# Attention's gate and residual: in the output weights and on TensorE, or on VectorE over the finished output

## The chip, the cores and the metric

The kernel runs on all 8 cores of one Trainium2 chip. Each core has TensorE (matrix products into PSUM), VectorE, ScalarE and GpSimd (element-wise work) and SyncE, which here issues the DMAs. They run their own instruction streams and wait for one another on semaphores. The metric is the device time of one launch in microseconds, that of the slowest core.

## What is computed

One transformer layer with adaptive layer norm: attention, then a mixture of experts, each with a gate and a residual.

```
mod = (silu(c) @ wmod).reshape(batch, 6, 1, dim)       # sa, ca, ga, sb, cb, gb
ga = sign(ga) * max(|ga|, 0.25)                        # gb the same
h = layernorm(x) * (1 + ca) + sa
x = x + ga * attention(h, Wqkv, Wout)                  # 16 heads of 128; softmax in fp32
h = layernorm(x) * (1 + cb) + sb
x = x + gb * experts(h)                                # 64 experts, top 8, width 96
```

There are 2 x 512 tokens of width 256, all in float32. The gate ga is one number per output column (and batch), the same for every token. So `ga * (o @ Wout)` can be had in two ways: with the columns of Wout multiplied by ga ahead of the product, or with its result multiplied by ga.

## The kernel before

Every core takes 128 tokens, and the 512 tokens of their batch as keys. The program is written as one stream for each engine, with waits on named semaphores; the order within a stream is the order of the code.

The 16 heads are done in 4 groups (HG) of 4 (GH). For a group g, TensorE makes the queries (`query`), the queries times the key weights (`query_key`), the scores against the normalised tokens (`scores`), transposes the probabilities (`transpose_probs`, L913), multiplies them by the normalised tokens (`mixing`, L932 to L939), then by the value weights (`value`, L955; `last_value`, L971, for the last group in two halves), and by the output weights (`output`, L983 and L987). Products that need float32 accuracy are made from pairs of fp32r tiles, a high part that ScalarE rounds and a low part that VectorE or GpSimd gets by subtraction: three products for each such pair.

For the output, the tile `wvo` holds a group's value weights and output weights. GpSimd multiplies the output weights by the gates in place (`scale_output`, L366), ScalarE makes their high part (`output_high`, L468), GpSimd the low part (`output_low`, L373). All output products of all groups add up in one PSUM bank, `out_bank`. What they add to is the core's own x: `residual` (L995) puts it there as identity times x, in full float32, ahead of group 0's value product. So `out_bank` ends as x + ga * attention, with no further work.

ScalarE's stream around group 0's end is: exponentials, query copy, two expert conversions (`high`, L488), `output_high(0)`, `mix_copy(0)` (L459, the second half of the mixing product into SBUF), the high part of the heads' output, and so on. VectorE copies the other half (L646). `value(0)` on TensorE takes the two halves in turn, and waits for each copy.

GpSimd's stream is: low parts for the tokens, the normalising of probabilities for groups 0 and 1 (L357), then scale and low part for groups 0 and 1, and from there on low parts of early expert weights, probabilities, scale and low part for groups 2 and 3. The gates come from `gate_rows` on TensorE into `out_bank` early on; VectorE copies them (L662, `rows_copied`) and clamps them in four steps among group 0's work (L669 to L677, `gates_done`).

After the last output product TensorE computes the second shift and scale columns (L841) and the second gate's rows (L848), then transposes the normalised tile xn2 (L1060). In the meantime VectorE takes statistics of `out_bank` (L592, L597, L600), GpSimd the reciprocal root (L383), VectorE copies `out_bank` to x1 (L758) and normalises (L605). From the transposes ScalarE and VectorE make the input of the experts in high and low parts (L558, L765, L770). The expert loop on TensorE then runs 16 groups of 4 experts, with the router's product `route` (L1068), which overwrites `out_bank`, in its first pass. At the end VectorE makes `moe_gated` (L821) and y = moe_gated + x1 (L824).

Of the kernel before, what the change touches and what calls it, by code (L numbers as in the profile page):

```python
# [7 lines left out]
ALU = mybir.AluOpType  # L8
# [6 lines left out]
P = 128  # L15
BANK = 512
BATCH, SEQ, DIM = 2, 512, 256
# [4 lines left out]
KT = SEQ // P  # L22
GH = 4
# [24 lines left out]
def build_program():  # L48
    nc = bass.Bass("TRN2", target_bir_lowering=False)
# [16 lines left out]
    with ctx:  # L66
        def sem(name):
            return ctx.enter_context(nc.semaphore(name))
# [8 lines left out]
        x_own = sb(ctx, "x_own", [P, DIM])  # L77
        ident = sb(ctx, "ident", [P, P])
# [4 lines left out]
        gates = sb(ctx, "gates", [P, 2, DIM])  # L83
# [56 lines left out]
        x1 = sb(ctx, "x1", [P, DIM])  # L140
# [22 lines left out]
        out_bank = bank[7]  # L163
# [28 lines left out]
        v_ready, o_hi_done, o_lo_done, o_done = sem("v_ready"), sem("o_hi_done"), sem("o_lo_done"), sem("o_done")  # L192
        wo_hi_done, wo_lo_done = sem("wo_hi_done"), sem("wo_lo_done")
        v_half_ready, o_half_hi_done, o_half_lo_done = sem("v_half_ready"), sem("o_half_hi_done"), sem("o_half_lo_done")
        wo_scaled, x1_done, xt2_act_ready = sem("wo_scaled"), sem("x1_done"), sem("xt2_act_ready")
        xt2_dve_ready, h2_done, h2_hi_done, h2_lo_done = sem("xt2_dve_ready"), sem("h2_done"), sem("h2_hi_done"), sem("h2_lo_done")
        logits_ready, top8_done, shifted_done, struck_done = sem("logits_ready"), sem("top8_done"), sem("shifted_done"), sem("struck_done")
        expd_done, kept_done, kept_inv_done = sem("expd_done"), sem("kept_done"), sem("kept_inv_done")
# [41 lines left out]
        def wo_of(g):  # L240
            return wvo[g % 2][:, 1, :]
# [110 lines left out]
        def _(pool):  # L352
# [4 lines left out]
                nc.gpsimd.tensor_tensor(probs[g % 2][:, j, :], probs[g % 2][:, j, :],  # L357
                                        row_inv[:, col:col + 1].broadcast_to([P, SEQ]), ALU.mult).then_inc(norm_done, 1)

            def scale_output(g):  # L360

                if g == 0:
                    pool.wait_ge(gates_done, 1)
                pool.wait_ge(wvo_loaded[g % 2], 16 * (g // 2 + 1))
                wo = wo_of(g).rearrange("p (j d) -> p j d", d=DIM)
                nc.gpsimd.tensor_tensor(wo, wo, gates[:, 0:1, :].broadcast_to([P, GH, DIM]), ALU.mult).then_inc(wo_scaled, 1)  # L366

            def output_low(g):
                if g >= 2:
# [30 lines left out]
                for j in range(GH):  # L400
                    normalise(g, j)
            for g in range(2):
                scale_output(g)
                output_low(g)
            for g in range(2, HG):
                for part in range(PAIRED):
                    low(g - 2, part, early_lo_done)
                if g == HG - 1:
                    output_low(g - 1)
                for j in range(GH):  # L410
                    normalise(g, j)
                scale_output(g)
            low(2, GATE, early_lo_done)
            output_low(HG - 1)
            low(2, UP, early_lo_done)
# [5 lines left out]
        def _(act):  # L421
# [39 lines left out]

            def output_high(g):

                act.wait_ge(wo_scaled, g + 1)
                if g >= 2:

                    act.wait_ge(o_done, g - 1)
                nc.scalar.activation(wo_hi[g % 2], wo_of(g), ACT.Copy).then_inc(wo_hi_done, 1)  # L468
# [120 lines left out]
        def _(dve):  # L589
            def token_stats(t0, t1, src_of):  # L590
                for t in range(t0, t1):
                    nc.vector.bn_stats(bn[:, t, :], src_of(t)).then_inc(stats_done, 1)  # L592
# [160 lines left out]


            dve.wait_ge(o_done, HG)
            token_stats(KT, KT + 1, lambda t: out_bank[:, 0:DIM])
            token_variance(KT, KT + 1, 3)
            nc.vector.tensor_copy(x1[:], out_bank[:, 0:DIM]).then_inc(x1_done, 1)  # L758
            dve.wait_ge(x1_done, 1)
            normalise(KT, KT + 1, 3, lambda t: x1[:], lambda t: xn2[:])  # L760
            columns(head_bank[:, 0:2 * DC * 2], cols_b, cols_b_ready, cols_b_copied, cols_b_done)
            dve.wait_ge(cols_b_done, 1)
# [64 lines left out]
        def _(pe):  # L827
# [147 lines left out]
            def output(g, heads, hi_done, lo_done, count, stop=False):  # L975

                for j in heads:
                    q, cols = slice(j * P, (j + 1) * P), slice(j * DIM, (j + 1) * DIM)
                    if j == heads[0]:
                        pe.wait_ge(wo_lo_done, g + 1)  # L980
                        pe.wait_ge(hi_done, count)
                    for weights in (wo_hi[g % 2], wo_lo[g % 2]):
                        nc.tensor.matmul(out_bank[:, 0:DIM], o_hi[:, q], weights[:, cols], start=False, stop=False)  # L983
                pe.wait_ge(lo_done, count)
                for j in heads:
                    q, cols = slice(j * P, (j + 1) * P), slice(j * DIM, (j + 1) * DIM)
                    last = nc.tensor.matmul(out_bank[:, 0:DIM], o_lo[:, q], wo_hi[g % 2][:, cols], start=False,  # L987
                                            stop=(stop and j == heads[-1]))
                if heads[-1] == GH - 1:
                    last.then_inc(o_done, 1)  # L990

            def residual():

                pe.wait_ge(rows_copied, 1)
                nc.tensor.matmul(out_bank[:, 0:DIM], ident[:], x_own[:], start=True, stop=False)  # L995

            pe.wait_ge(zeros_ready, 1)
# [23 lines left out]
            for g in range(HG - 2):  # L1023
                for j in range(GH):
                    transpose_probs(g, j)
                    scores(g + 1, j)
                query(g + 2)
                mixing(g)

                if g == 0:  # L1030
                    residual()
                else:
                    output(g - 1, LATE_HEADS, o_hi_done, o_lo_done, g)
                value(g)
                query_key(g + 2)
                output(g, EARLY_HEADS, o_hi_done, o_lo_done, g + 1)
# [134 lines left out]
```

## Time and profile before

| | |
|---|---|
| median of 3 runs | 168.54 us (168.0, 168.54, 168.99) |
| the profiled execution | 169.56 us, of which the span of its slowest core is 168.0 us |
| spans of the eight cores | 164.6 to 168.0 us |
| TensorE matmul / weight load busy | 154.7 us / 139.4 us |
| VectorE busy | 86.5 us in 208 instructions |
| ScalarE busy | 82.9 us in 150 instructions |
| GpSimd busy | 56.4 us in 44 instructions |
| HBM read | 29.56 MB |

The page is one profiled execution, on the slowest of its cores. A timeline row gives start and duration in microseconds, engine, line, operation and tiles; several like instructions may stand in one row. What stands in brackets is how long the engine was idle ahead of it and what ended that. TensorE's float32 products show as two records each. Ends of matmuls are modelled, starts are not.

### The profile page before, as it was taken

To read this page: it belongs to the slowest core of one execution; us is meant where nothing else is said; L and a number is where in the kernel's file an instruction comes from. 1 tells how busy PE (TensorE), PEld (TensorE's weight loads), DVE (VectorE), ACT (ScalarE), POOL (GpSimd) and SP (SyncE) were. 2 spreads that over 40 slices of the span, in tenths; PEclk is the share of its full clock that TensorE was granted. 3 is DMA by queue.
4 is the path that set the end of the run, shared out by engine and by line. 5 is a ranking of instruction groups with operands and counts; after the bars stand their busy time and mean duration, and the time that the engine had idled before them with its cause. 6 is when DMAs were issued, how large, how long until landed. Compare 5 with 4: busy or idle time off the path is not lost.

```text
span 168.0 us, 3082 instructions; the slowest of 8 cores (164.6 to 168.0 us)
## 1 busy us (share of the span) xinstructions
PE 154.7 (92%) x904; PEld 139.4 (83%) x904; DVE 86.5 (51%) x208; ACT 82.9 (49%) x150; POOL 56.4 (34%) x44
## 2 busy tenths in 40 slices
PE   6406999999999999999999999999999999999992
PEld 6305998788879888998889897989999999999981
DVE  0016373479404662068417127799977888422312
ACT  0031176747645764366739025697666655232220
POOL 1012035544768899935794931000000000000000
PEclk9965699999999999999999999999999999999998
DMA  1999999950004416059999999759994330000000
GB/s 15 40 312 341 334 329 310 338 218 2 4 0 138 205 35 252 0 139 300 314 270 333 357 333 357 290 129 330 315 392 154 96 99 0 0 0 0 4 0 31
DMA packets 8048, 29.89 MB, mean 178 GB/s; under 512 B 992, under 2 KB 1504, under 8 KB 7520
## 3 DMA queue, kind: packets, MB, share of 16 engines
q1 hardware_dynamic: 8032, 29.69, 55.2%
q8 instruction: 8, 0.13, 0.3%
q14 instruction: 8, 0.07, 0.1%
HBM read 29.56 MB, written 0.13 MB: 177 GB/s over the span
## 4 chain that ended last, share of the span: by engine, by line
PE 80%; DMA 6%; DVE 3%; issue 3%; ACT 2%; POOL 2%; SPq 0%; DVEq 0%; ACTq 0%; POOLq 0%
PE bank L1110 12%; PE bank L1083 7%; PE bank L1092 7%; PE bank L1084 7%; DMA wmod_scale_a<-scale_a 6%; PE bank L913 4%; PE bank L865 4%; PE bank L830 4%; PE bank L832 4%; PE bank L831 4%; PE bank L1103 3%; PE bank L932 3%; PE bank L939 3%; PE bank L933 3%; PE bank L881 3%
## 5 line engine op out<-in xcount | busy, mean ns | idle before, releaser
L488 ACT ACTIVATE we_hi<-raw 128x768 fp32r<-128x768 f32 x32 | 25.2, 844 | 1.3 <-PE bank L987 1.3
L1083 PE MATMUL bank<-we_hi,h_hi 128*128 128x384 f32 x64 | 25.1, 392 | 0.4 <-ACT h_hi L558 0.4
L804 DVE SCALAR_TENSOR_TENSOR hidden<-bank,kept,silu_g 128x96 f32<-128x96 f32 x64 | 16.0, 312 | 15.6 <-PE bank L1092 15.5
L1110 PE MATMUL bank<-down_w,hidden_t 128*128 128x256 f32 x96 | 23.2, 379 | 0.0
L791 DVE TENSOR_TENSOR we_lo<-raw,we_hi 128x768 fp32r<-128x768 f32 x24 | 21.9, 954 | 0.0
L1084 PE MATMUL bank<-we_lo,h_hi 128*128 128x384 f32 x64 | 21.5, 336 | 0.0
L569 ACT ACTIVATE hidden_t<-bank 128x384 f32<-128x384 f32 x16 | 7.9, 491 | 25.0 <-PE bank L1103 25.0
L357 POOL TENSOR_TENSOR probs<-probs,row_inv 128x512 f32<-128x512 f32 x16 | 16.5, 1042 | 10.5 <-DVE row_inv L634 10.4
L1110 PEld LDWEIGHTS bank<-down_w,hidden_t 128*128 128x128 f32 x96 | 17.8, 190 | 1.7
L1092 PE MATMUL bank<-we_hi,h_lo 128*128 128x384 f32 x64 | 16.4, 338 | 0.0
L443 ACT ACTIVATE probs<-bank,neg_max 128x512 f32<-128x512 f32 x16 | 11.0, 685 | 7.6 <-DVE neg_max L629 7.6
L638 DVE TENSOR_TENSOR pt_lo<-bank,pt_hi 128x512 fp32r<-128x512 f32 x16 | 10.7, 687 | 7.6 <-ACT pt_hi L451 7.6
L378 POOL TENSOR_TENSOR we_lo<-raw,we_hi 128x768 fp32r<-128x768 f32 x8 | 14.5, 1836 | 0.0
L830 PE MATMUL bank<-h_hi,qk_hi 128*128 128x512 f32 x32 | 13.7, 429 | 0.0
L932 PE MATMUL bank<-pt_hi,xn_hi 128*128 128x512 f32 x32 | 12.9, 403 | 0.0
L1083 PEld LDWEIGHTS bank<-we_hi,h_hi 128*128 128x128 f32 x64 | 12.1, 189 | 1.0 <-issue 0.6
L832 PE MATMUL bank<-h_hi,qk_lo 128*128 128x512 f32 x32 | 12.6, 395 | 0.0
L933 PE MATMUL bank<-pt_hi,xn_lo 128*128 128x512 f32 x32 | 12.6, 394 | 0.0
L831 PE MATMUL bank<-h_lo,qk_hi 128*128 128x512 f32 x32 | 12.5, 392 | 0.0
L1084 PEld LDWEIGHTS bank<-we_lo,h_hi 128*128 128x128 f32 x64 | 12.1, 189 | 0.3
L629 DVE TENSOR_REDUCE neg_max<-bank 128x1 f32<-128x512 f32 x16 | 11.0, 687 | 2.6 <-PE bank L832 2.6
L1092 PEld LDWEIGHTS bank<-we_hi,h_lo 128*128 128x128 f32 x64 | 11.5, 188 | 0.0
(124 smaller groups left out, 275.6 us busy)
## 6 DMA issues: line engine op xcount, KB each, us to landing
raw<-experts SPq DMA_DIRECT2D x16, 768.0 KB, 11.2
down_w<-experts SPq DMA_DIRECT2D x16, 384.0 KB, 8.0
wqk<-wqk SPq DMA_DIRECT2D x8, 512.0 KB, 10.8
wvo<-wvo SPq DMA_DIRECT2D x4, 1024.0 KB, 12.1
wmod_b<-wmod SPq DMA_DIRECT2D x1, 768.0 KB, 14.8
x_rest<-x SPq DMA_DIRECT2D x1, 384.0 KB, 11.1
wmod_scale_a<-scale_a SPq DMA_DIRECT2D x1, 256.0 KB, 10.6
wmod_shift_a<-wmod SPq DMA_DIRECT2D x1, 256.0 KB, 10.9
```

Source lines behind the costliest of these rows:

```text
L357: nc.gpsimd.tensor_tensor(probs[g % 2][:, j, :], probs[g % 2][:, j, :], row_inv[:, col:col + 1].broadcast_to([P, SEQ]), ALU.mult).then_inc ...
L488: nc.scalar.activation(we_hi[n % SPLIT][:, part, :], raw[raw_place(n)][:, part, :], ACT.Copy).then_inc(we_hi_done[part], 1)
L791: nc.vector.tensor_tensor(we_lo[n % SPLIT][:, part, :], raw[raw_place(n)][:, part, :], we_hi[n % SPLIT][:, part, :].bitcast(F32), ALU.subt ...
L830: nc.tensor.matmul(dst, hi, moving_hi, start=start, stop=False)
L831: nc.tensor.matmul(dst, hi, moving_lo, start=False, stop=False)
L832: return nc.tensor.matmul(dst, lo, moving_hi, start=False, stop=stop)
L932: nc.tensor.matmul(wide_bank[c][:], xn_hi[:, k, d], hi, start=(k == 0), stop=False)
L933: nc.tensor.matmul(wide_bank[c][:], xn_lo[:, k, d], hi, start=False, stop=False)
L1083: nc.tensor.matmul(bank_cols, h2_hi[:, c, :], we_hi[n % SPLIT][:, part, cols], start=(c == 0), stop=False)
L1084: nc.tensor.matmul(bank_cols, h2_hi[:, c, :], we_lo[n % SPLIT][:, part, cols], start=False, stop=False)
L1092: last = nc.tensor.matmul(bank_cols, h2_lo[:, c, :], we_hi[n % SPLIT][:, part, cols], start=False, stop=(c == DC - 1))
L1110: last = nc.tensor.matmul(down_bank[:, 0:DIM], hidden_t[n % 2][:, k, :], down_w[n % DOWNS][:, k * DIM:(k + 1) * DIM], start=(n == 0 and k ...
```

## The change

GpSimd's `scale_output` is gone; ScalarE's `output_high` waits for the transfer of the weights instead of for the scaling. TensorE's `residual` is gone; the first output product of group 0 starts the sum in `out_bank`, and waits ahead of that for VectorE's copy of the gate rows, which lie in the same bank. When `out_bank` is finished, VectorE multiplies it by the gates into xn2, adds x_own to get x1, and takes the statistics from x1. The copy of `out_bank` to x1 is gone. xn2 is overwritten by the normalised tile afterwards, as before.

```diff
--- before.py
+++ after.py
@@ -192,7 +192,7 @@
         v_ready, o_hi_done, o_lo_done, o_done = sem("v_ready"), sem("o_hi_done"), sem("o_lo_done"), sem("o_done")
         wo_hi_done, wo_lo_done = sem("wo_hi_done"), sem("wo_lo_done")
         v_half_ready, o_half_hi_done, o_half_lo_done = sem("v_half_ready"), sem("o_half_hi_done"), sem("o_half_lo_done")
-        wo_scaled, x1_done, xt2_act_ready = sem("wo_scaled"), sem("x1_done"), sem("xt2_act_ready")
+        out_gated, x1_done, xt2_act_ready = sem("out_gated"), sem("x1_done"), sem("xt2_act_ready")
         xt2_dve_ready, h2_done, h2_hi_done, h2_lo_done = sem("xt2_dve_ready"), sem("h2_done"), sem("h2_hi_done"), sem("h2_lo_done")
         logits_ready, top8_done, shifted_done, struck_done = sem("logits_ready"), sem("top8_done"), sem("shifted_done"), sem("struck_done")
         expd_done, kept_done, kept_inv_done = sem("expd_done"), sem("kept_done"), sem("kept_inv_done")
@@ -357,13 +357,6 @@
                 nc.gpsimd.tensor_tensor(probs[g % 2][:, j, :], probs[g % 2][:, j, :],
                                         row_inv[:, col:col + 1].broadcast_to([P, SEQ]), ALU.mult).then_inc(norm_done, 1)
 
-            def scale_output(g):
-
-                if g == 0:
-                    pool.wait_ge(gates_done, 1)
-                pool.wait_ge(wvo_loaded[g % 2], 16 * (g // 2 + 1))
-                wo = wo_of(g).rearrange("p (j d) -> p j d", d=DIM)
-                nc.gpsimd.tensor_tensor(wo, wo, gates[:, 0:1, :].broadcast_to([P, GH, DIM]), ALU.mult).then_inc(wo_scaled, 1)
 
             def output_low(g):
                 if g >= 2:
@@ -400,7 +393,6 @@
                 for j in range(GH):
                     normalise(g, j)
             for g in range(2):
-                scale_output(g)
                 output_low(g)
             for g in range(2, HG):
                 for part in range(PAIRED):
@@ -409,7 +401,6 @@
                     output_low(g - 1)
                 for j in range(GH):
                     normalise(g, j)
-                scale_output(g)
             low(2, GATE, early_lo_done)
             output_low(HG - 1)
             low(2, UP, early_lo_done)
@@ -461,7 +452,7 @@
 
             def output_high(g):
 
-                act.wait_ge(wo_scaled, g + 1)
+                act.wait_ge(wvo_loaded[g % 2], 16 * (g // 2 + 1))
                 if g >= 2:
 
                     act.wait_ge(o_done, g - 1)
@@ -753,10 +744,13 @@
 
 
             dve.wait_ge(o_done, HG)
-            token_stats(KT, KT + 1, lambda t: out_bank[:, 0:DIM])
+            dve.wait_ge(gates_done, 1)
+            nc.vector.tensor_tensor(xn2[:], out_bank[:, 0:DIM], gates[:, 0, :], ALU.mult).then_inc(out_gated, 1)
+            dve.wait_ge(out_gated, 1)
+            nc.vector.tensor_tensor(x1[:], xn2[:], x_own[:], ALU.add).then_inc(x1_done, 1)
+            dve.wait_ge(x1_done, 1)
+            token_stats(KT, KT + 1, lambda t: x1[:])
             token_variance(KT, KT + 1, 3)
-            nc.vector.tensor_copy(x1[:], out_bank[:, 0:DIM]).then_inc(x1_done, 1)
-            dve.wait_ge(x1_done, 1)
             normalise(KT, KT + 1, 3, lambda t: x1[:], lambda t: xn2[:])
             columns(head_bank[:, 0:2 * DC * 2], cols_b, cols_b_ready, cols_b_copied, cols_b_done)
             dve.wait_ge(cols_b_done, 1)
@@ -979,8 +973,12 @@
                     if j == heads[0]:
                         pe.wait_ge(wo_lo_done, g + 1)
                         pe.wait_ge(hi_done, count)
-                    for weights in (wo_hi[g % 2], wo_lo[g % 2]):
-                        nc.tensor.matmul(out_bank[:, 0:DIM], o_hi[:, q], weights[:, cols], start=False, stop=False)
+                        if g == 0 and j == 0:
+
+                            pe.wait_ge(rows_copied, 1)
+                    for half, weights in enumerate((wo_hi[g % 2], wo_lo[g % 2])):
+                        nc.tensor.matmul(out_bank[:, 0:DIM], o_hi[:, q], weights[:, cols], start=(g == 0 and j == 0 and half == 0),
+                                         stop=False)
                 pe.wait_ge(lo_done, count)
                 for j in heads:
                     q, cols = slice(j * P, (j + 1) * P), slice(j * DIM, (j + 1) * DIM)
@@ -988,12 +986,6 @@
                                             stop=(stop and j == heads[-1]))
                 if heads[-1] == GH - 1:
                     last.then_inc(o_done, 1)
-
-            def residual():
-
-                pe.wait_ge(rows_copied, 1)
-                nc.tensor.matmul(out_bank[:, 0:DIM], ident[:], x_own[:], start=True, stop=False)
-
 
 
             pe.wait_ge(zeros_ready, 1)
@@ -1027,9 +1019,7 @@
                 query(g + 2)
                 mixing(g)
 
-                if g == 0:
-                    residual()
-                else:
+                if g > 0:
                     output(g - 1, LATE_HEADS, o_hi_done, o_lo_done, g)
                 value(g)
                 query_key(g + 2)
```

## Rows read from the trace of the kernel before

**Rows 1.** The page, its head and its sections 1 and 2 (tenths of full clock)

```profile
span 168.0 us, 3082 instructions; the slowest of 8 cores (164.6 to 168.0 us)
...
PE 154.7 (92%) x904; PEld 139.4 (83%) x904; DVE 86.5 (51%) x208; ACT 82.9 (49%) x150; POOL 56.4 (34%) x44
...
PEclk9965699999999999999999999999999999999998
```

**Rows 2.** What TensorE waited for: total us, times, longest us

```profile
PE bank L1006 <- DVE xn L605: 7.8, 1, 7.8
...
PE bank L955 <- ACT mix L459: 0.3, 1, 0.3
```

**Rows 3.** GpSimd's line 366: count, min/median/max ns, first and last start

```profile
L366 POOL TENSOR_TENSOR wvo<-wvo,gates x4: 2387/2390/2391, 45.5 to 83.9; 128x1024 f32<-128x1024 f32 x4
```

**Rows 4.** The chain that ended last, 40 to 52 us: start, us, what

```profile
45.51 2.40 POOL wvo L366
```

**Rows 5.** Timeline 67 to 73 us, TensorE and then ScalarE: start, us, what, [idle before]

```profile
68.35 0.28 PE L983 MATMUL bank<-we_hi 128*128 128x256 f32 x1
...
68.70 2.02 PE L955 MATMUL bank<-mix,wvo 128*128 128x128 f32 x16
70.55 1.95 PE L881 MATMUL bank<-q_t,wqk 128*128 128x128 f32 x16
...
68.67 0.78 ACT L459 ACTIVATE mix<-bank,cols_a 128x512 f32<-128x512 f32 x1 [3.54 <-PE bank L939]
```

**Rows 6.** Timeline of the first value product, TensorE

```profile
48.13 0.59 PE L995 MATMUL bank<-x_own,ident 128*128 128x256 f32 x2
...
48.56 1.05 PE L955 MATMUL bank<-mix,wvo 128*128 128x128 f32 x8
...
49.87 1.13 PE L955 MATMUL bank<-mix,wvo 128*128 128x128 f32 x8 [0.25 <-ACT mix L459]
```

**Rows 7.** Timeline, ScalarE, 45 to 50 us

```profile
45.22 0.84 ACT L488 ACTIVATE we_hi<-raw 128x768 fp32r<-128x768 f32 x1
48.00 1.06 ACT L468 ACTIVATE we_hi<-wvo 128x1024 fp32r<-128x1024 f32 x1 [1.94 <-POOL wvo L366]
48.96 0.76 ACT L459 ACTIVATE mix<-bank,cols_a 128x512 f32<-128x512 f32 x1
```

**Rows 8.** Timeline, 100.8 to 103 us, VectorE and GpSimd

```profile
100.84 0.43 DVE L592 BATCH_NORM_STATS2 bn<-bank 128x6 f32<-128x256 f32 x1 [0.73 <-PE bank L987]
...
101.37 0.18 DVE L597 BATCH_NORM_AGGREGATE mean_var<-bn 128x2 f32<-128x6 f32 x1
...
101.73 0.41 DVE L758 COPY x<-bank 128x256 f32<-128x256 f32 x1
101.96 0.55 POOL L383 TENSOR_TENSOR rstd<-var_eps,minus_half 128x1 f32<-128x1 f32 x1 [3.66 <-DVE var_eps L600]
...
102.61 0.41 DVE L605 TENSOR_SCALAR xn<-x,mean_var,rstd 128x256 f32<-128x256 f32 x1 [0.47 <-POOL rstd L383]
```

**Rows 9.** The same stretch, TensorE's weight loads

```profile
103.14 0.44 PEld L1060 LDWEIGHTS bank<-ident,xn 128*128 128x128 f32 x4 [0.16 <-issue]
```

**Rows 10.** Timeline, VectorE, operations like those added

```profile
13.73 1.07 DVE L592 BATCH_NORM_STATS2 bn<-x_rest 128x6 f32<-128x256 f32 x3
...
98.79 0.42 DVE L657 TENSOR_TENSOR we_lo<-bank,we_hi 128x256 fp32r<-128x256 f32 x1 [4.35 <-ACT we_hi L481]
...
164.92 0.48 DVE L821 SCALAR_TENSOR_TENSOR moe_gated<-bank,kept_inv,gates 128x256 f32<-128x256 f32 x1 [4.74 <-PE bank L1110]
165.51 0.42 DVE L824 TENSOR_TENSOR y_sb<-moe_gated,x 128x256 f32<-128x256 f32 x1
```

**Rows 11.** Timeline of core 5, TensorE's first transposes

```profile
9.98 0.66 PE L1006 MATMUL bank<-ident,xn 128*128 128x128 f32 x2 [3.90 <-DVE xn L605]
```

**Rows 12.** Core 5 by windows: stretch, busy by engine, granted clock, DMA share, GB/s

```profile
10.00:12.00 2.00, 1.20 (x5) 0.84 (x5) 1.52 (x7) 0.51 (x2) 0.12 (x1) 0.50 0.93 250
12.00:16.00 4.00, 4.00 (x15) 3.64 (x16) 1.53 (x5) 0.46 (x1) 0.73 (x1) 0.50 1.00 319
```

## The prediction

> **What bounds the kernel now.** I read the profile from the outside in. First the page's head and engine totals: TensorE is busy 154.7 of 168.0 us, every other engine about half or less, and the cores' spans run from 164.6 to 168.0 us [rows 1]. Next the list of what TensorE waited for. On the slowest core it names 7.8 us ahead of the attention, which the change doesn't touch, and inside the attention a wait of 0.3 us for ScalarE's mix copy [rows 2]. So between about 14 us and the end there is hardly any wait to win back. GpSimd is busy 56.4 us, and all of that except what holds up TensorE is free. A change can help here in two ways: fewer TensorE columns, or the removal of one of those few short stops. It can hurt wherever it makes another engine late in front of TensorE.
>
> The profiled execution took 169.56 us: a span of 168.0 and 1.56 around it. That is 1.02 above the median of 168.54, and I assume the difference the change makes is the same in both. The spread of the three runs is 168.0 to 168.99.
>
> **What is removed: four products on GpSimd, 2.39 us each** [rows 3]. The question is who waits for them. The first held up ScalarE's conversion by 1.9 us [rows 7], the second by less, the third and fourth nobody. For the second I count nothing: after that conversion TensorE has no wait listed, since it is working through the transposes and scores of the next group. For the low parts that GpSimd computes later, and for the transfers that SyncE issues behind them, I count nothing either, since no wait on them stands in TensorE's list. This cover is TensorE's own queue of work, and it costs nothing unless one of those waits was about to appear; removing work from GpSimd only moves it away.
>
> The first product is on the chain that ended last: 2.40 us of GpSimd from 45.51 [rows 4], then ScalarE's conversion L468, then ScalarE's mix copy L459, then TensorE's value product L955. It doesn't follow that 2.4 us come back, because the mix copy has a second input, the mixing product. In the next group of heads the TensorE instruction behind that product starts at 68.35 and ScalarE's mix copy at 68.67, 0.32 later, with ScalarE idle and waiting for it [rows 5]; the group after that shows the same distance. In the first group TensorE's next instruction, the residual product L995, starts at 48.13 [rows 6], so the mix copy could start at 48.13 + 0.32 = 48.45 instead of 48.96. The conversion L468 (1.06 us) then goes into ScalarE's gap after 45.22 + 0.84 = 46.06 [rows 7] and ends near 47.1, well before 48.45. With 0.77 us for the copy (0.76 here, 0.78 in later groups) it ends at 49.22; the value product's second half started 0.15 after the copy's end (48.96 + 0.76 = 49.72, against 49.87 [rows 6, 7]), so it now starts at 49.37. That is 0.50 us earlier than 49.87.
>
> **What is removed: the residual product, two TensorE records.** It holds 48.13 to 48.56, 0.43 us [rows 6]. Is it on top of the 0.50? No. Without it, the value product's first half runs from 48.13. Sixteen such records take 70.55 - 68.70 = 1.85 us [rows 5], so eight take 0.93, and the first half is through at 49.06. It then stands until 49.37, the time at which ScalarE is ready. The residual product filled a hole that is there anyway; only 0.50 comes back for the two removals together. The bounds: nothing, if the mix copy starts as late as before; and 0.81 if it starts in time, which is the 0.43 and today's stop (48.56 + 0.93 = 49.49 to 49.87, so 0.38). I take 0.50, the value by the 0.32 of the like place.
>
> The new wait of the first output product is on the gate rows' copy L662, which lies ahead of the clamped gates that GpSimd reads at 45.51 [rows 4]. The product comes behind the value product and is never held by it: nothing. The start flag moves and costs nothing.
>
> **What is added: two VectorE operations ahead of the second layer norm.** After the last output product, TensorE does the shift/scale columns L841 and the gate rows L848, and then transposes the normalised tile (L1060). Meanwhile VectorE, GpSimd and VectorE again make that tile: statistics 100.84, aggregate 101.37, GpSimd's power 101.96, normalise 102.61 to 103.02 [rows 8]; the first weight load of the transposes is at 103.14, after 0.16 us without one [rows 9]: VectorE's chain already ends last, by a little. Whatever is put ahead of the statistics goes straight to the span; there is no cover. The copy to x1 (L758) that is removed ran from 101.73 to 102.14 beside GpSimd's power [rows 8], so its removal gives nothing.
>
> The product reads PSUM and SBUF, 128x256, as L657 does in 0.42 us; the sum reads SBUF twice, like L824 in 0.42 with GpSimd idle [rows 10]. Each is followed by an operation that waits for it. From L821's end (164.92 + 0.48) to L824 is 0.11 us, from the statistics' end (100.84 + 0.43) to the aggregate 0.10 [rows 8, 10]. So each adds 0.42 + 0.10 = 0.52, together +1.04, which I take. From above: both as dear as L821, 0.48 + 0.10 each, 1.16. From below: as if no operation waited for the one ahead, at the pace of three statistics in a row, 1.07 / 3 = 0.36 each [rows 10], 0.71. The true value is near the upper end, as the waits are in the code.
>
> Behind TensorE's transposes, columns copy, first hidden products, router and first expert product all wait for them, and shift with them. SyncE's expert loads don't wait on this chain, so TensorE meets data that is at least as ready as before. At the very end nothing changes: y is still made by L821 and L824.
>
> Sum: -0.50 + 1.04 = +0.54 us. Profiled execution 169.56 + 0.54 = 170.1; median 168.54 + 0.54 = 169.1.
>
> **A rule beside the rows.** The Trainium skill (VectorE: DVE Perf Modes, "The DRAIN you can't avoid") says that a semaphore between VectorE operations costs nothing extra, since the next one waits for the pipeline to empty in either case. The rows differ: 0.36 us an operation where nothing is waited for, 0.53 and 0.59 from start to start where the next waits [rows 8, 10]. By that rule the sum would be that of rival 2.
>
> **Rivals.**
> 1. *Nothing comes back at the value product (slower).* ScalarE's mix copy starts near 48.96 as before, because the mixing product, and not GpSimd's scaling, decides it there. For it: TensorE's list puts only 0.3 us down to that copy [rows 2], and the matmul ends on which I lean are modelled. Against it: the 0.32 of the later group, and ScalarE's conversion ending just ahead of 48.96. Price: the whole +1.04, 169.6. The result is beyond 0.5% as soon as less than 0.20 us comes back.
> 2. *The addition is cheap or partly hidden.* VectorE's operations overlap as unwaited ones do: 0.71 - 0.50 = +0.21, 168.8; with the full 0.81 back, -0.10, 168.4. For it: the three statistics in a row. Against it: L821 to L824.
> 3. *TensorE's clock falls after the longer stop.* The stop ahead of L1060 grows from 0.16 to 1.2 us. With today's stop the granted clock is full (2.4 GHz) there, as nearly everywhere behind the start [rows 1]. On core 5, where TensorE was idle for 3.9 us in the start [rows 11], it was then 0.50 (1.2 GHz) from 10 to 16 us [rows 12]. Such a stretch of 6 us loses half of itself, 3.0 us: 172.1. Against it: no fall anywhere after a stop as short as 1.2 us. The Trainium skill (TensorE: Matmul & The Clock Gate, section on the HAM clock gate) has idleness as the cause of such a fall.
> 4. *The start decides.* The spans differ by up to 3.4 us between cores [rows 1], and core 5 shows how: idle time and clock in the start differ. The slowest core's draw can hide a difference of half a microsecond: anything from 168.1 to 170.2.
>
> **How the numbers follow.** About 0.5% (0.84 us, so below 167.7 or above 169.4) is what a measurement of this kernel can tell from no change. Forecast 0.66 (of it same 0.54, slower 0.11, faster 0.01, by the spread of runs); rival 1 0.13 (slower 0.10, same 0.03); rival 2 0.10 (same 0.09, faster 0.01); rival 3 0.04, slower; rival 4 0.07 (faster 0.04, slower 0.03). Together: faster 0.06, same 0.66, slower 0.28. The range: the bounds of the sum are -0.10 (0.71 - 0.81) and +1.16 (1.16 - 0), so 168.4 to 169.7; with the spread of the runs, some 0.3 down and 0.5 up, 168.1 to 170.2.
>
> **What would show it.** In the profile of the changed kernel: ScalarE's conversion L468 of the first group follows the expert conversions without a wait; its mix copy starts 0.32 after TensorE's next instruction; TensorE still stops some 0.3 us inside the value product, with no residual product ahead of it. VectorE shows product, sum and statistics at 0.52 us from start to start, and TensorE stands 1.2 us ahead of L1060. GpSimd's busy time falls by 4 x 2.39 = 9.6 us, and nothing else moves. The prediction is wrong if the mix copy isn't earlier, if VectorE's added pair takes less than 0.8 us, or if a new wait stands in the expert loop.

## The result and the profile after

The changed kernel takes 171.74 us (median of 6 runs, 170.84 to 172.31) against 168.76 for the kernel before (6 runs): a ratio of 1.0149, 95% interval 1.0114 to 1.0184 (an estimate of its own, not the quotient of the two medians). It is slower by some 3 us, where 0.5 was forecast. In some executions below, cores of one die are disturbed, with a granted clock of 0.79 to 0.92 and times of 179 us and more: three of six of b_stop3 and one of twelve of b_dvescale, which are left out, and two of the kernel before; the ratios leave these out and six more, five of them with second falls, so that they understate the falls a little.

The page of the changed kernel, head and sections 1 and 2, beside [rows 1]:

```profile
span 170.7 us, 3072 instructions; the slowest of 8 cores (166.0 to 170.7 us)
...
PE 157.8 (92%) x902; PEld 142.6 (84%) x902; DVE 87.2 (51%) x209; ACT 83.1 (49%) x150; POOL 47.0 (28%) x40
...
PEclk9955599999999999999999996599999999999999
```

GpSimd has lost 9.4 of its 56.4 us and four instructions, as expected. TensorE has two records less (902 for 904) and yet 3.1 us more of busy time. The row of its granted clock says where: besides the dip in the start, which the kernel before has too, there is a second one, slices 25 and 26 of 40, behind the attention. The list of cores shows that it isn't the whole chip:

```profile
core 0: 169.0 us, clock 0.950
core 1: 166.0 us, clock 1.000
core 2: 166.5 us, clock 0.969
core 3: 167.8 us, clock 0.967
core 4: 166.1 us, clock 1.000
core 5: 170.7 us, clock 0.940
core 6: 169.3 us, clock 0.950
core 7: 167.1 us, clock 0.967
```

Cores 1 and 4 kept the full clock (2.4 GHz) throughout. A mean of 0.966 to 0.979 is here a core that fell for a while in the start. Cores 0, 5 and 6 fell a second time, and they are the three slowest. Core 5 in windows (stretch, its length, busy time by engine with instructions, granted clock, DMA share, GB/s):

```profile
102.00:103.00 1.00, 0.78 (x4) 0.35 (x2) 0.22 (x2) 0.00 (x0) 0.53 (x1) 1.00 1.01 362
103.00:104.00 1.00, 0.31 (x2) 0.34 (x3) 0.66 (x3) 0.00 (x0) 0.02 (x1) 0.73 0.96 399
104.00:109.00 5.00, 4.94 (x18) 4.57 (x17) 2.84 (x13) 1.84 (x4) 0.00 (x0) 0.50 0.31 120
...
110.00:111.00 1.00, 1.00 (x7) 1.00 (x6) 1.00 (x3) 1.00 (x3) 0.00 (x0) 0.86 0.00 0
111.00:120.00 9.00, 9.00 (x55) 8.74 (x55) 9.00 (x22) 7.24 (x13) 0.00 (x0) 1.00 0.79 241
```

and core 1 in one of the same stretches:

```profile
104.00:109.00 5.00, 4.96 (x30) 4.67 (x29) 4.64 (x14) 4.60 (x8) 0.00 (x0) 1.00 0.20 41
```

Between 103 and 111 us core 5 ran at 0.50 (1.2 GHz) for 0.27 / 0.5 = 0.54 us of the first window, all of the six microseconds to 110, and 0.28 of the last: 6.8 us, over the start of the expert loop. What precedes it is the stop that the change lengthened. VectorE of core 5, and TensorE's weight loads behind it, beside [rows 8, 9]:

```profile
100.30 0.42 DVE L748 TENSOR_TENSOR xn<-bank,gates 128x256 f32<-128x256 f32 x1 [0.79 <-PE bank L985]
100.83 0.42 DVE L750 TENSOR_TENSOR x<-xn,x_own 128x256 f32<-128x256 f32 x1
101.36 0.43 DVE L583 BATCH_NORM_STATS2 bn<-x 128x6 f32<-128x256 f32 x1
...
103.13 0.41 DVE L596 TENSOR_SCALAR xn<-x,mean_var,rstd 128x256 f32<-128x256 f32 x1 [0.80 <-POOL rstd L376]
...
103.66 0.71 PEld L1050 LDWEIGHTS bank<-ident,xn 128*128 128x128 f32 x4 [1.28 <-issue]
```

Product, sum and statistics start 0.53 us apart. TensorE has no weight load for 1.28 us ahead of L1050, where it was 0.16. Its list of waits has a line that wasn't there:

```profile
PE bank L1050 <- DVE xn L596: 0.9, 1, 0.9
```

The other end of the change, group 0's value product, on ScalarE and TensorE beside [rows 6, 7]:

```profile
44.38 1.58 ACT L479 ACTIVATE we_hi<-raw 128x768 fp32r<-128x768 f32 x2
45.85 1.06 ACT L459 ACTIVATE we_hi<-wvo 128x1024 fp32r<-128x1024 f32 x1
48.32 0.78 ACT L450 ACTIVATE mix<-bank,cols_a 128x512 f32<-128x512 f32 x1 [1.41 <-PE bank L933]
...
48.06 2.31 PE L949 MATMUL bank<-mix,wvo 128*128 128x128 f32 x16
50.21 1.06 PE L875 MATMUL bank<-q_t,wqk 128*128 128x128 f32 x8
```

The conversion L459 now follows the expert conversions at once, and the mix copy L450 starts at 48.32 behind 1.41 us of idleness, 0.26 after TensorE's next instruction. From TensorE's next instruction behind the mixing product to the start of L875 it is 50.21 - 48.06 = 2.15 us. In the kernel before it was 2.70, from 48.13 [rows 6] to

```profile
50.83 1.95 PE L881 MATMUL bank<-q_t,wqk 128*128 128x128 f32 x16
```

A measure without the luck of the start. The slowest core's time holds what its loads and its clock did in the first 20 us. The time from the first transposes of probabilities (around 31 us) to the core's end doesn't. For core 3 of the kernel before the transposes stand at

```profile
30.90 0.63 PE L913 MATMUL bank<-ident,probs 128*128 128x128 f32 x4 [0.23 <-DVE qk_lo L623]
```

and its span is 165.5, so 134.6 us. Over all eight cores of that profile it is 134.5 to 134.6. For cores 1 and 5 of the changed kernel:

```profile
30.89 0.63 PE L907 MATMUL bank<-ident,probs 128*128 128x128 f32 x4 [0.21 <-DVE qk_lo L614]
...
33.34 0.63 PE L907 MATMUL bank<-ident,probs 128*128 128x128 f32 x4 [0.22 <-DVE qk_lo L614]
```

Core 1: 166.0 - 30.89 = 135.1, and so for all five cores that didn't fall a second time (135.08 to 135.14). Core 5: 170.7 - 33.34 = 137.4; cores 0 and 6: 137.1 and 137.2. So the work of the change costs +0.55 us, and the second fall 2.0 to 2.3 on top for the core that has it. This stretch is called the tail below.

### The profile page after: what moved, and what is told of

Same layout as the page of the kernel before. It is cut to its first block, busy times and chain, and to the rows that moved or that the text cites. A ratio compares the mean times of both kernels' runs of the same rounds, so it can differ in the third digit from the quotient of the medians.

```text
span 170.7 us, 3072 instructions; the slowest of 8 cores (166.0 to 170.7 us)
## 1 busy us (share of the span) xinstructions
PE 157.8 (92%) x902; PEld 142.6 (84%) x902; DVE 87.2 (51%) x209; ACT 83.1 (49%) x150; POOL 47.0 (28%) x40
## 4 chain that ended last, share of the span: by engine, by line
PE 80%; DMA 7%; DVE 4%; issue 3%; ACT 2%; SPq 2%; POOLq 0%; DVEq 0%; ACTq 0%
PE bank L1100 12%; PE bank L1073 7%; PE bank L1082 7%; PE bank L1074 7%; DMA wqk<-wqk 7%; PE bank L927 4%; PE bank L933 4%; PE bank L926 4%; PE bank L859 4%; PE bank L907 4%; PE bank L824 4%; PE bank L826 4%; PE bank L825 3%; PE bank L949 3%; PE bank L1093 3%
## 5 line engine op out<-in xcount | busy, mean ns | idle before, releaser
L1073 PE MATMUL bank<-we_hi,h_hi 128*128 128x384 f32 x64 | 26.1, 407 | 0.1
L1074 PE MATMUL bank<-we_lo,h_hi 128*128 128x384 f32 x64 | 22.4, 350 | 0.0
L1082 PE MATMUL bank<-we_hi,h_lo 128*128 128x384 f32 x64 | 17.1, 350 | 0.0
L1073 PEld LDWEIGHTS bank<-we_hi,h_hi 128*128 128x128 f32 x64 | 12.9, 201 | 0.7 <-issue 0.4
L1074 PEld LDWEIGHTS bank<-we_lo,h_hi 128*128 128x128 f32 x64 | 12.8, 200 | 0.3
L1082 PEld LDWEIGHTS bank<-we_hi,h_lo 128*128 128x128 f32 x64 | 12.0, 197 | 0.0
```

Source lines behind the costliest of these rows:

```text
L1073: nc.tensor.matmul(bank_cols, h2_hi[:, c, :], we_hi[n % SPLIT][:, part, cols], start=(c == 0), stop=False)
L1074: nc.tensor.matmul(bank_cols, h2_hi[:, c, :], we_lo[n % SPLIT][:, part, cols], start=False, stop=False)
L1082: last = nc.tensor.matmul(bank_cols, h2_lo[:, c, :], we_hi[n % SPLIT][:, part, cols], start=False, stop=(c == DC - 1))
```

## The experiments

Each was compared with the kernel before on the same chip. There were three chips: one for b_removed, b_stop1, b_stop2 and a_fill (the kernel before had a median of 168.97 us there), one for after2, a_waitfirst, b_stop3 and b_stop2w (168.84), one for a_pad05, b_pad29, b_dvescale and b_noresid (169.10).

"Fell again" counts cores with a mean granted clock of 0.952 or less. For the kernel before they are the cores of its 65 undisturbed executions beside the other runs. The count is a lower bound. A second fall on a core without one in the start gives 0.98 and escapes it, as core 2 of a_waitfirst's profile (169.9 us). Going by 0.98 together with a span of 169 us or more, there are two such cores each in the changed kernel, after2 and a_pad05, three in a_waitfirst, and none in b_stop1, b_stop2, b_stop2w, a_fill, b_removed and b_noresid. The count misses also a second fall that is shorter, or that follows a short one in the start: five of the six in b_stop3's profile. The diffs below are excerpts, and `...` marks a gap.

| kernel | median us | ratio (95%) | tail, us | fell again |
|---|---|---|---|---|
| before | 168.76 | 1 | 134.5 to 134.6 | 0 of 520 |
| changed | 171.74 | 1.0149 (1.0114 to 1.0184) | 135.1; fallen 137.1 to 137.4 | 11 of 48 |
| b_removed | 168.01 | 0.9939 (0.9907 to 0.9971) | 134.0 to 134.1 | 0 of 40 |
| b_noresid | 168.97 | 1.0004 (0.9973 to 1.0035) | 134.5 to 134.7 | 0 of 80 |
| b_stop1 | 169.39 | 1.0026 (1.0003 to 1.005) | 135.0 to 135.2 | 0 of 80 |
| b_stop2 | 170.50 | 1.0089 (1.0053 to 1.0124) | 135.6 to 135.7 | 0 of 40 |
| a_fill | 169.30 | 1.0007 (0.9979 to 1.0034) | 135.1 to 135.2 | 0 of 80 |
| after2 (changed, again) | 170.65 | 1.0075 (1.0037 to 1.0114) | 135.1 to 135.2 | 11 of 96 |
| a_waitfirst | 171.28 | 1.0127 (1.0086 to 1.0167) | 135.0 to 135.1; fallen 137.0 to 137.1 | 5 of 48 |
| b_stop2w | 169.84 | 1.0053 (1.003 to 1.0076) | 135.6 to 135.7 | 0 of 64 |
| b_stop3 | 171.57 | 1.0141 (1.01 to 1.0182) | 136.2; fallen 137.2 to 138.6 | 1 of 24 by the count; 6 of the 8 profiled |
| a_pad05 | 170.43 | 1.0086 (1.0051 to 1.0121) | 135.8 to 135.9 | 2 of 80 |
| b_pad29 | 174.25 | 1.0245 (1.0184 to 1.0307) | 138.4 to 138.5; fallen 140.4 | 7 of 48 |
| b_dvescale | 168.31 | 0.9959 (0.9934 to 0.9983) | 134.0 to 134.1 | 0 of 88 |

### Is it the stop?

The theory was that the longer stop lets the clock fall (rival 3 of the prediction); against it stood that something in the removals costs time, and the clock is by chance.

**b_removed**: the removals alone, so that gate and residual are missing from the attention's result. An excerpt, against the kernel before (the new start flag and its wait are in it, as in the changed kernel):

```diff
-                scale_output(g)
...
-                if g == 0:
-                    residual()
```

> The kernel before without the scaling on GpSimd and without the residual product, and with nothing in their place: statistics and x1 are taken from the finished output as before, so gate and residual of the attention are left out of the result. Theory 'clock': 168.76 - 0.50 = 168.3, no fall behind 100 us, since the stop stays 0.16. Theory 'work': the removals themselves bring the loss, 170 or more.

Tail 134.0 to 134.1, so -0.5, and no core fell again. The removals cost nothing; they save what was worked out for them. (The median moved by more, -0.96. The other half lies ahead of the tail, and what makes it isn't known.)

**b_stop2**: the addition alone, its result thrown away.

```diff
+            nc.vector.tensor_tensor(xn2[:], out_bank[:, 0:DIM], gates[:, 0, :], ALU.mult).then_inc(delayed, 1)
+            dve.wait_ge(delayed, 1)
+            nc.vector.tensor_tensor(xn2[:], xn2[:], x_own[:], ALU.add).then_inc(delayed, 1)
+            dve.wait_ge(delayed, 2)
             token_stats(KT, KT + 1, lambda t: out_bank[:, 0:DIM])
```

> The kernel before, with the two VectorE operations of the change (product of the finished output and the gates, sum with x) put ahead of the statistics and their result thrown away: scaling on GpSimd and the residual product on TensorE stay, the output is the same. Only TensorE's stop ahead of the transposes of the normalised tile grows, from 0.16 to about 1.2 us. Theory 'clock' (the longer stop lets TensorE's granted clock fall on some cores in some executions, for some 6.8 us at half speed): several cores at 0.95 or less for the mean granted clock, time 168.76 + 1.04 + 2 to 2.5 = 171.8 to 172.3. Theory 'work' (the changed kernel lost its time to something else that the removals brought, and the clock is by chance): 168.76 + 1.04 = 169.8, no fall behind 100 us.

Tail 135.6 to 135.7: +1.05, the sum for two operations. But not one of 40 cores fell again, which the clock theory had expected. A miss that had to be followed up.

**b_stop1**: only the first of the two operations.

> The kernel before with one VectorE operation (the product, thrown away) ahead of the statistics: the stop grows to about 0.7 us. Theory 'clock': between, either no fall and 168.76 + 0.52 = 169.3, or falls on fewer cores than with two operations and 169.3 to 171.5. Theory 'work': 169.3.

Tail +0.5, no fall in 80: beyond its own length, a stop of 0.7 us did no harm.

**a_fill**: the changed kernel with TensorE kept at work in the stop.

```diff
             gate_rows(gate_b_bank, wmod_b[:, 2])
+            for _ in range(5):
+                nc.tensor.matmul(bank[2][:, 0:P], h_own[:, 0, :], h_own[:, 0, :], start=True, stop=True)
```

> The changed kernel with five idle products (128x128, float32, of zeros, into a PSUM bank that nobody reads) behind the second gate's rows, about 1.1 us that lie in TensorE's stop. Theory 'clock': no core falls behind 100 us, and the time is the sum that was forecast, 168.76 - 0.50 + 1.04 = 169.3, with 0.1 more where the products end late. Theory 'work': 171.7 as the changed kernel, or more.

The operand h_own isn't zero at this point: it has held the normalised tokens since the start. The products are idle only in that nobody reads them. Its timeline in the stop (L1046 are the idle products, L1052 the transposes):

```profile
101.91 1.28 PE L1046 MATMUL bank<-h_own 128*128 128x128 f32 x10
102.43 0.41 DVE L596 TENSOR_SCALAR xn<-x,mean_var,rstd 128x256 f32<-128x256 f32 x1 [0.80 <-POOL rstd L376]
...
103.03 0.60 PE L1052 MATMUL bank<-ident,xn 128*128 128x128 f32 x4
```

The transposes still start 0.2 us after the normalised tile is ready, the tail is that of the changed kernel's unfallen cores, and no core of 80 fell again. The whole loss beyond the forecast is gone: 169.30, ratio 1.0007. So the stop is needed for the second fall. By b_stop2 it didn't seem to be enough.

### Why did the same stop do no harm in the kernel before?

**after2**: the changed kernel on the chip of the next three.

> The changed kernel once more, on the same chip and beside the others of this call, to have its share of falls there. Theory 'stop' (the 1.2 us stop ahead of the transposes is enough, on such cores whose clock happens to be judged badly there): falls behind 100 us on about one core in four, 171.7. Theory 'chip' (the falls were those of one chip): none, 169.5.

The falls are there (11 of 96) but fewer than at first (11 of 48), and the median is 170.65. The five executions without one took 168.82 to 169.56, the seven with one 170.6 to 171.2 and once 172.6: the kernel has two times, and its median says how often a core is hit.

**a_waitfirst**: the order of two waits.

```diff
-            dve.wait_ge(o_done, HG)
             dve.wait_ge(gates_done, 1)
+            dve.wait_ge(o_done, HG)
```

> The changed kernel with VectorE's two waits ahead of the product in the other order, the gates' first, so that the last wait is on the finished output: VectorE starts some 0.06 us earlier, and TensorE's listed wait is 0.85 instead of 0.91, as in the kernel before with two operations put in, where no core fell. Theory 'edge' (these 0.06 us decide): no falls, 168.97 + 0.48 = 169.5. Theory 'stop' (the 0.06 decide nothing): falls as in the changed kernel, 171.6.

The wait is shorter (0.85), the tail 0.05 shorter, and cores fell all the same, 5 of 48 by the count and three more at 0.98. The edge theory is out.

**b_stop2w**: b_stop2 with the second wait, so the changed kernel's stop in the kernel before.

> The kernel before with two VectorE operations put in, and with the change's second wait (on the gates) ahead of them, so that the stop is that of the changed kernel to 0.01 us, with scaling and residual as before. Theory 'edge' and theory 'stop': falls as in the changed kernel, about one core in four, 168.97 + 1.1 + 2 = 172.1. Theory 'pair': none, 170.1.

```profile
PE bank L1066 <- DVE xn L606: 0.9, 1, 0.9
```

The same 0.9 us as in the changed kernel, and 0 of 64 fell, against 11 of 96 of after2 on the same chip. Together with b_stop2 it is 0 of 104, against 22 of 144 for the changed kernel. Length alone doesn't decide.

**b_stop3**: one operation more, a stop of 1.7 us.

> The kernel before with three VectorE operations put ahead of the statistics: TensorE's stop is 1.7 us. Theory 'stop' and theory 'edge': falls on as many cores as in the changed kernel or more, 168.97 + 1.57 + 2 = 172.5. Theory 'pair' (a stop alone isn't enough, and it takes the removals on GpSimd and TensorE as well): none, 170.5.

In the profiled execution six of eight cores fell again, three of them for 6.8 us and three for 3.4. The count shows only one of these six, so it can't be compared with those of the other kernels. In the kernel before, with scaling and residual in place, a longer stop does it too: the removals aren't needed for a fall.

Left was the place of the stop. The removals bring it 0.53 us nearer to the start. The next two move it without touching its length or anything between. They ran on a third chip, and after2 and b_stop2w did not, so the chip is a rival for what they show; but the two also differ from each other on that one chip.

**b_pad29**: b_stop2w with TensorE work that nobody needs, 50 us ahead of the stop.

```diff
                 pe.wait_ge(rows_copied, 1)
+                for _ in range(7):
+                    nc.tensor.matmul(out_bank[:, 0:DIM], ident[:], x_own[:], start=True, stop=True)
+                nc.tensor.matmul(out_bank[:, 0:P], ident[:], x_own[:, 0:P], start=True, stop=True)
```

> The kernel before with the two VectorE operations and the wait ahead of the statistics (stop 1.2 us, in 8 executions no core fell), and with about 2.9 us of TensorE work that nobody needs ahead of group 0's value product. Scaling and residual stay. Theory 'place': the stop comes at another distance from the start, and cores fall behind 100 us, about one in four to one in eight: 168.9 + 1.1 + 2.9 + 1.5 = 174.4. Theory 'pair': none, 172.9.

7 of 48 fell again, in five of six executions, 174.25 against 174.4 expected. Core 0 of its profile (columns as above):

```profile
105.00:106.00 1.00, 0.18 (x1) 0.00 (x0) 0.53 (x3) 0.00 (x0) 0.44 (x1) 0.77 1.26 284
106.00:111.00 5.00, 4.84 (x17) 4.50 (x18) 2.75 (x13) 1.43 (x4) 0.00 (x0) 0.50 0.90 324
```

The tails are 138.4 to 138.5, and 172.9 - 32.47 = 140.4 on core 0, 2.0 more. Nothing was removed here. New against b_stop2w are the place of the stop, the work that moved it, and the chip.

**a_pad05**: the changed kernel, its stop moved back by the 0.5 us.

```diff
                 query_key(g + 2)
+                if g == 0:
+                    pe.wait_ge(rows_copied, 1)
+                    nc.tensor.matmul(out_bank[:, 0:DIM], ident[:], x_own[:], start=True, stop=True)
+                    nc.tensor.matmul(out_bank[:, 0:64], ident[:], x_own[:, 0:64], start=True, stop=True)
                 output(g, EARLY_HEADS, o_hi_done, o_lo_done, g + 1)
```

> The changed kernel with some 0.5 us of TensorE work that nobody needs (two products into the still unused output bank) behind group 0's value product, so 50 us ahead of the stop. The stop itself isn't touched: 1.2 us, listed wait 0.91. Theory 'place' (the stop is long enough to be dangerous, but the clock falls only where the stop lies unluckily after what the core did before, and the 0.53 us that the removals save moved it there): hardly any falls, so that the kernel with more work is the faster one, 168.9 + 0.54 + 0.53 = 169.9 or a little less against 170.7 to 171.7 of the changed kernel. Theory 'pair' (the removals on GpSimd and TensorE themselves make the clock fall): falls as before, 171.2 to 172.2.

2 of 80 instead of 22 of 144 (with the cores at 0.98 it is 4 and 26), and instead of 7 of 48 of b_pad29 on the same chip. The padding took 0.7 us (tail 135.8), and 170.43 isn't below after2's 170.65 by more than the runs differ, so it was no gain. The expected 169.9 was missed mainly by work: the tail is 1.3 longer than before, on a kernel before of 169.10. The direction is that of the place theory, not of the pair theory.

The kept traces give the place a measure: how long after the end of the start's fall TensorE comes to the transposes behind the stop. For core 5 of the changed kernel, which fell again, and core 3, which didn't, the start's fall ends in these windows:

```profile
21.00:22.00 1.00, 1.00 (x9) 1.00 (x8) 0.81 (x1) 0.11 (x1) 0.00 (x0) 0.73 1.05 328
...
20.00:21.00 1.00, 1.00 (x9) 1.00 (x8) 0.15 (x1) 0.60 (x1) 0.00 (x0) 0.81 1.08 320
```

That is 21.54 and 20.38. Core 5's transposes start at 103.69, 82.15 us later; core 3's at 103.04, 82.66 later. Worked out in the same way for all profiled cores with a fall in the start and a listed wait of 0.84 to 0.92, the four that fell again in the changed kernel and a_waitfirst stand at 82.15 to 82.60. The 32 that didn't, in these two, after2, a_pad05, b_stop2 and b_stop2w, stand at 82.66 to 84.71. The kernel before with the stop comes to 82.88 at the earliest, and the removals bring it nearer by their 0.53. In b_pad29 the fallen core stands at 85.90 and the six others at 86.37 or more. And the second fall itself began at a fixed distance from the end of the first: 81.92 us on those four cores, 85.34 in b_pad29, 85.33 on all six of b_stop3. Place and length are both needed: two cores of b_stop1 at 82.53 and 82.56, and one of a_fill at 82.59, kept their clock. This was read off afterwards, from few fallen cores and with a gap of only 0.06 us between the groups; no run was made to test it.

### The price of each removal, and a better version

**b_noresid**: the residual product alone removed, so that x is missing from the attention's result.

> The kernel before without the residual product on TensorE and nothing in its place, so x is left out of the attention's result; the scaling stays on GpSimd. By the prediction's step the 0.43 us of the product only filled a hole in front of ScalarE's mix copy: from the first transposes of probabilities to the end 134.56 us as before, time 168.9. If the product was on the path: 134.1 and 168.5.

Core 6 of it, TensorE and then ScalarE:

```profile
47.12 1.05 PE L955 MATMUL bank<-mix,wvo 128*128 128x128 f32 x8
48.83 1.13 PE L955 MATMUL bank<-mix,wvo 128*128 128x128 f32 x8 [0.66 <-ACT mix L459]
...
46.96 1.06 ACT L468 ACTIVATE we_hi<-wvo 128x1024 fp32r<-128x1024 f32 x1 [1.93 <-POOL wvo L366]
47.93 0.76 ACT L459 ACTIVATE mix<-bank,cols_a 128x512 f32<-128x512 f32 x1
```

The first half starts at once, and then TensorE waits 0.66 us for the mix copy, where it was 0.25. Tail unchanged, ratio 1.0004: the 0.43 us of the product had only filled a hole.

**b_dvescale**: group 0's scaling on VectorE, the rest on GpSimd as before (what VectorE gets; GpSimd's scaling of group 0 is gone).

```diff
+                    if g == 0:
+                        dve.wait_ge(gates_done, 1)
+                        dve.wait_ge(wvo_loaded[0], 16)
+                        wo = wo_of(0).rearrange("p (j d) -> p j d", d=DIM)
+                        nc.vector.tensor_tensor(wo, wo, gates[:, 0:1, :].broadcast_to([P, GH, DIM]), ALU.mult).then_inc(wo_scaled, 1)
                     mix_copy(g)
```

> The kernel before with only group 0's scaling of the output weights moved from GpSimd to VectorE, ahead of its half of the mix copy (a stretch in which VectorE is idle for 1.2 us). Nothing is added to the second layer norm's chain, so the stop stays 0.16. All theories: ScalarE's conversion and mix copy start as in the changed kernel, and with the residual still in front TensorE's second half of the value product comes 0.38 us earlier (49.49 instead of 49.87): 168.9 - 0.38 = 168.5, no falls behind 100 us. If VectorE's operation is held up by GpSimd's at the same time, less.

VectorE, ScalarE, GpSimd and TensorE of its slowest core:

```profile
43.43 1.23 DVE L749 TENSOR_TENSOR wvo<-wvo,gates 128x1024 f32<-128x1024 f32 x1
...
45.01 1.05 ACT L469 ACTIVATE we_hi<-wvo 128x1024 fp32r<-128x1024 f32 x1
47.46 0.78 ACT L460 ACTIVATE mix<-bank,cols_a 128x512 f32<-128x512 f32 x1 [1.40 <-PE bank L945]
...
42.50 3.05 POOL L357 TENSOR_TENSOR probs<-probs,row_inv 128x512 f32<-128x512 f32 x2 [1.10 <-DVE row_inv L635]
...
47.20 0.59 PE L1001 MATMUL bank<-x_own,ident 128*128 128x256 f32 x2
47.62 1.95 PE L961 MATMUL bank<-mix,wvo 128*128 128x128 f32 x16
49.41 1.95 PE L887 MATMUL bank<-q_t,wqk 128*128 128x128 f32 x16
```

VectorE's 1.23 us fit into its idle time. GpSimd's two normalisations beside it took 3.05 us where two took 2.11 in the changed kernel, so the two did get in each other's way, and GpSimd bore it. The mix copy starts 0.26 after L1001, and the sixteen value records run without a stop, 49.41 - 47.62 = 1.79. Tail -0.48, ratio 0.9959: this is the only kernel here that keeps gate and residual whole and beats the one before, and it takes the one wait that the change really removed without giving anything to the second layer norm.

## Why the prediction failed, step by step

**The four products on GpSimd: right.** They were worth 0.50 us by the prediction, not 9.6 and not 2.4. b_removed has -0.5 in the tail. At the place itself it was 2.70 - 2.15 = 0.55; the small excess is in the mix copy, which starts 0.26 after TensorE's next instruction instead of the 0.32 of [rows 5].

**The residual product fills a hole: right.** b_noresid: tail 134.5 to 134.7, no change, and the wait listed went from 0.25 to 0.66.

**Two VectorE operations with nothing to cover them: right.** +1.04 forecast, +1.05 in b_stop2. The change's second wait adds about 0.05 (a_waitfirst), which I hadn't counted. The Trainium skill (VectorE: DVE Perf Modes, "The DRAIN you can't avoid") says that a semaphore costs nothing extra. The trace differs: the added operations start 0.53 us apart, and by that rule, as the prediction worked it out, it would have been rival 2, with +0.21 instead of the +0.55 of the tail.

**Sum of the work: right, and not the result.** +0.54 forecast, +0.55 measured between cores that didn't fall. A kernel whose slowest core of eight counts isn't timed by such cores.

**Rival 3: this is the step that failed.** The prediction named the mechanism and its trigger, a stop ahead of L1060 growing from 0.16 to 1.2 us, and gave it 0.04, with the ground "no fall anywhere after a stop as short as 1.2 us". That was no evidence: the rows showed a stop of 0.16 us here and one of 3.9 in the start, and nothing of about 1.2 behind the start, so the trace couldn't show one way or the other what 1.2 us does. In the sum the fall stood at nothing. What the runs showed in its place: 0.7 us no falls (0 of 80), 1.2 us depends on the place (0 of 104 to 22 of 144), 1.7 us made cores fall in the kernel before as well (six of the eight profiled), and with the stop filled none (0 of 80). It needs to hit one core of eight, so 15 in 100 cores make most executions slow: 1 - 0.85^8 = 0.73, if they were independent; 13 of the changed kernel's 18 executions had such a core (one of them at 0.98). The prediction's chance was nowhere multiplied over the eight cores. And the range stopped at 170.2, at the bounds of the work, with a named rival at 172.1 outside it.

**Its price: about right.** 3.0 us was half of a 6 us stretch. Measured were 6.8 us at half clock, and 2.0 to 2.3 in the tail, not half of 6.8. Some 0.4 of the difference is a wait for ScalarE's h_hi that core 1 of the changed kernel has behind the transposes and the fallen core 5 hasn't; the rest isn't explained. 0.54 + 2.25 on 168.76 gives 171.6; measured 171.74.

The Trainium skill (TensorE: Matmul & The Clock Gate, section on the HAM clock gate) says that the clock follows how busy TensorE has recently been. a_fill agrees, 0 of 80 with the stop filled.

**What stays open.** That the stop is needed is shown by a_fill, and that its length alone doesn't decide by b_stop2w beside after2 on one chip. That its place decides is argued from b_pad29, a_pad05 and the distances read off the traces; b_pad29 and b_stop2w weren't run on the same chip. Why the second fall keeps its distance to the first isn't shown, nor what sets the place on a core that didn't fall in the start, such as core 2 of a_waitfirst. The falls of b_stop3 don't follow the same bound (83.60 to 85.14 us, with an unfallen core at 84.63). Whether the sparse products L841 ahead of the stop help the fall wasn't tried.

## What to carry to other kernels

A stop of a saturated TensorE isn't priced at its length. Where a change lengthens one to a size that the trace of before doesn't contain, put the price of a clock fall into the range, and multiply its chance by the number of cores when the slowest counts. If the stop can't be avoided, a few idle products in it (here 1.1 us of them, which cost less than 0.1 us) are the cheap insurance. And an engine's busy time says nothing of what its removal is worth: of 9.6 us on GpSimd 0.5 came back, and one 2.4 us operation moved to an idle engine brought as much as all four removed.

## What was unexpected about the hardware

- TensorE's clock fell at a stop of 1.2 us on about one core in seven (22 of 144), and the same stop in a kernel in which it comes half a microsecond later did nothing (0 of 104).
- The second fall began 81.92 us after the end of the first on four cores, and 85.33 or 85.34 on seven others: its time looks tied to the clock's own earlier change, not only to the stop.
- With 2.9 us of work added 50 us ahead of the stop, and the stop as long as before, the falls were back (7 of 48, on another chip).
- VectorE's operation with two SBUF inputs of 128x1024 took 1.23 us beside GpSimd's, and lengthened GpSimd's pair from 2.11 to 3.05 us.
